# Layer 0's weight remainders made by accumulating DMA, with moved places of a mask, of recurrence results and of the first loads

## The diff under test

The low part of a weight piece is no longer a subtraction on GpSimd (12 of 16 pieces) or VectorE (4). ScalarE writes the high part, then its negative into `w0_lo`; a DMA issued by GpSimd then adds the raw weights from memory onto it. There are 8 pieces of 1,600 columns in place of 16 of 800. `down` and `up` wait for the pieces' DMAs. Beside that: the first windows, half of the first context and the small parameters are loaded on ScalarE's queue; only one head pair's windows are repaired on VectorE (the second pair reads `taps_d`); two of three early products move from VectorE to GpSimd; the mask of step 1 is made one group earlier on VectorE, ahead of `add_conv(2)` and `add_conv(3)`; and the last two recurrence results are divided, turned and added at the first groups of steps 5 and 6.

```diff
-Z_DVE = ((0, 0), (0, 1), (1, 0))
-PATCHED = 2
+Z_DVE = ((0, 1),)
+PATCHED = 1
-LOW0_AT = {0: (3,), 1: (4,), 2: (5,), 3: (6, 7), 4: (8,), 5: (9, 10), 6: (11,)}
+LOW0_AT = {0: (2,), 1: (3,), 2: (4,), 3: (5,), 4: (6,), 5: (7,)}
-LAST0_AT = {7: 12, 8: 13, 9: 14, 10: 15}
-HIGH0_AT = {0: (8, 9), 1: (10, 11), 2: (12, 13), 3: (14, 15)}
+HIGH0_AT = {0: (3,), 1: (4,), 2: (5,), 3: (6,), 4: (7,)}
-FIRST = {"stats": 2, "norm": 4, "logits": 5, "best": 6, "chosen": 6, "places": 7, "weights": 8, "gT": 8}
+FIRST = {"stats": 2, "norm": 4, "logits": 5, "best": 5, "chosen": 5, "places": 7, "weights": 8, "gT": 8}
+LAYER1_LATE = {"norm": 3, "logits": 4, "best": 5, "chosen": 5, "places": 5, "weights": 9, "gT": 6}
-WKV1 = {"kT": 0, "values": 1, "scan_b": 1, "scan_a": 2, "inv0": 3, "inv1": 4, "divided": 6, "y": 6, "stats2": 6}
-WKV1_LAST = {"kT": 1, "values": 2, "scan_b": 2, "scan_a": 3, "inv0": 4, "inv1": 6}
-LAST_Y = (NPAIR + 2, 0)
+WKV1 = {"kT": 0, "values": 1, "scan_b": 1, "scan_a": 2, "inv0": 3, "inv1": 6, "stats2": 6}
+WKV1_LAST = {"kT": 1, "values": 2, "scan_b": 2, "scan_a": 3, "inv0": 6, "inv1": 6}
+Y_BEHIND = {(NPAIR + 1, 0): 2, (NPAIR + 2, 1): 3}
...
         def waits_low0(engine, columns):
-            n = pieces0(columns)
-            engine.wait_ge(s0_lo, min(n, LOW_POOL))
-            if n > LOW_POOL:
-                engine.wait_ge(s0_last, n - LOW_POOL)
+            for i in range(-(-columns * L0 // W0)):
+                engine.wait_ge(s0_lo[i], 16)
...
-            sp.dma_start(small[:], small_d).then_inc(small_in, 16)
-            sp.dma_start(cr0[:, 0], ctx_rev[:, 0, 0]).then_inc(ctx_in[0], 16)
-            windows(0, 2, toep_in[0])
             sp.dma_start(cr0[:, 1], ctx_rev[:, 0, 1]).then_inc(ctx_in[1], 16)
-            windows(2, 2, toep_in[1])
             x_half(1)
             sp.wait_ge(taps_out, 16)
+            windows(2, 2, toep_in[1])
...
+            plain = bass.AP(conv_pad.tensor, 0, [[1, P], [PADROW, 2], [1, 2 * P]])
+            act.dma_start(tz[:, 0:2], plain).then_inc(toep_in[0], 16)
+            act.dma_start(cr0[:, 0], ctx_rev[:, 0, 0]).then_inc(ctx_in[0], 16)
+            act.dma_start(small[:], small_d).then_inc(small_in, 16)
...
-            def low0(m):
-                pool.wait_ge(s0_hi, m + 1)
-                at = bass.ds(m * PC0, PC0)
-                pool.tensor_tensor(w0_lo[:, at], w0_raw[:, at], w0_hi[:, at].bitcast(F32),
-                                   ALU.subtract).then_inc(s0_lo, 1)
+            def low0(i):
+                part = slice(i * W0 // L0, (i + 1) * W0 // L0)
+                pool.wait_ge(s0_neg, i + 1)
+                pool.dma_start(w0_lo[:, part], w0[:, part], accum_op=ALU.add).then_inc(s0_lo[i], 16)
...
-            def high0(m):
-                at = slice(m * PC0, (m + 1) * PC0)
-                act.wait_ge(w0_in[m * L0 // NP0], 16)
-                act.activation(w0_hi[:, at], w0_raw[:, at], ACT.Copy).then_inc(s0_hi, 1)
+            def high0(i):
+                part = slice(i * W0 // L0, (i + 1) * W0 // L0)
+                act.wait_ge(w0_in[i], 16)
+                act.activation(w0_hi[:, part], w0_raw[:, part], ACT.Copy).then_inc(s0_hi, 1)
+                act.wait_ge(s0_hi, i + 1)
+                act.activation(w0_lo[:, part], w0_hi[:, part].bitcast(F32), ACT.Copy, scale=-1.0).then_inc(s0_neg, 1)
...
-            def last0(m):
-                at = slice(m * PC0, (m + 1) * PC0)
-                dve.wait_ge(s0_hi, m + 1)
-                dve.tensor_tensor(w0_lo[:, at], w0_raw[:, at], w0_hi[:, at].bitcast(F32), ALU.subtract)\
-                    .then_inc(s0_last, 1)
```

More of the change, by code:

```diff
@@ L51 @@
 W0 = D0 + NB0 * C
-NP0 = 16
-PC0 = W0 // NP0
-LOW_POOL = 12
 L0 = 8
@@ L144 @@
 WEIGHED_AT = {5: (1,), 6: (2, 3), 7: (4, 5), 8: (6, 7), 9: (8,)}
-LOW0_AT = {0: (3,), 1: (4,), 2: (5,), 3: (6, 7), 4: (8,), 5: (9, 10), 6: (11,)}
+LOW0_AT = {0: (2,), 1: (3,), 3: (4,), 4: (5,), 5: (6,), 6: (7,)}
 Z_AT = {0: 13, 1: 14, 2: 15}
-LAST0_AT = {7: 12, 8: 13, 9: 14, 10: 15}
-HIGH0_AT = {0: (8, 9), 1: (10, 11), 2: (12, 13), 3: (14, 15)}
-FIRST = {"stats": 2, "norm": 4, "logits": 5, "best": 6, "chosen": 6, "places": 7, "weights": 8, "gT": 8}
+HIGH0_AT = {0: (3,), 1: (4,), 2: (5,), 3: (6,), 4: (7,)}
+FIRST = {"stats": 2, "norm": 4, "logits": 5, "best": 5, "chosen": 5, "places": 7, "weights": 8, "gT": 8}
 LATER = {"stats": 0, "norm": 2, "logits": 3, "best": 4, "chosen": 5, "places": 6, "weights": 7, "gT": 8}
 LAYER1 = {"stats": 0, "norm": 2, "logits": 3, "best": 4, "chosen": 4, "places": 5, "weights": 9, "gT": 6}
+LAYER1_LATE = {"norm": 3, "logits": 4, "best": 5, "chosen": 5, "places": 5, "weights": 9, "gT": 6}
 WKV0 = {"kT": 0, "values": 1, "scan_b": 1, "scan_a": 2, "inv0": 3, "inv1": 6, "divided": 7, "y": 8, "stats2": 7}
-WKV1 = {"kT": 0, "values": 1, "scan_b": 1, "scan_a": 2, "inv0": 3, "inv1": 4, "divided": 6, "y": 6, "stats2": 6}
-WKV1_LAST = {"kT": 1, "values": 2, "scan_b": 2, "scan_a": 3, "inv0": 4, "inv1": 6}
-LAST_Y = (NPAIR + 2, 0)
+WKV1 = {"kT": 0, "values": 1, "scan_b": 1, "scan_a": 2, "inv0": 3, "inv1": 6, "stats2": 6}
+WKV1_LAST = {"kT": 1, "values": 2, "scan_b": 2, "scan_a": 3, "inv0": 6, "inv1": 6}
+Y_BEHIND = {(NPAIR + 1, 0): 2, (NPAIR + 2, 1): 3}
 def routing(m):
-    return FIRST if m == 0 else LATER if m < NPAIR - 1 else LAYER1
+    return FIRST if m == 0 else LATER if m < NPAIR - 1 else LAYER1 if m <= NPAIR else LAYER1_LATE
 def recurrence(m):
@@ L353, in build @@
         setup_dve, setup_act = sem("setup_dve"), sem("setup_act")
-        s0_hi, s0_lo, s0_last = sem("s0_hi"), sem("s0_lo"), sem("s0_last")
+        s0_hi, s0_neg = sem("s0_hi"), sem("s0_neg")
+        s0_lo = [sem(f"s0_lo{i}") for i in range(L0)]
         s1_hi, s1_lo = sem("s1_hi"), sem("s1_lo")
@@ L379, in build @@
         block = es.enter_context(nc.Block())
-        def pieces0(columns):
-            return -(-columns // PC0)
         def waits_low0(engine, columns):
-            n = pieces0(columns)
-            engine.wait_ge(s0_lo, min(n, LOW_POOL))
-            if n > LOW_POOL:
-                engine.wait_ge(s0_last, n - LOW_POOL)
+            for i in range(-(-columns * L0 // W0)):
+                engine.wait_ge(s0_lo[i], 16)
         def outer(engine, v, t, signal):
@@ L405, in windows @@
             def windows(first, n, signal):
[L406 to L409, removed]
+                src = bass.AP(taps_d.tensor, first * (3 * P), [[1, P], [3 * P, n], [1, 2 * P]])
                 sp.dma_start(tz[:, first:first + n], src).then_inc(signal, 16)
@@ L621, in gating1 @@
                                    ALU.mult).then_inc(g_ok, 1)
+            z_of(0)
             rstd_q(0)
@@ L632, in _ @@
             z_of(10)
-            low0(1)
             rstd(0)
@@ L636, in _ @@
             xT_low(0)
-            low0(2)
+            low0(1)
             z_of(12)
@@ L643, in _ @@
                 p, at, rec = m - 2, routing(m), recurrence(m)
-                if (m, g) == LAST_Y:
-                    divided(NPAIR - 1)
-                if 0 < m < STEPS - 1 and g == at["stats"]:
+                if m > NPAIR and g == 0 and m - 3 < NPAIR:
+                    divided(m - 3)
+                if 0 < m <= NPAIR and g == at["stats"] or (m, g) in Y_BEHIND:
                     rstd(m + 1)
-                if 0 <= p < NPAIR - 1 and g == rec["divided"]:
+                if 0 <= p < 2 and g == rec["divided"]:
                     divided(p)
@@ L715, in _ @@
                 q_turned(b)
-            for m in range(4):
-                high0(m)
+            high0(0)
+            high0(1)
             def normed(n):
@@ L800, in _ @@
             turned(0)
-            high0(4)
-            high0(5)
             exp0(0)
-            high0(6)
-            high0(7)
+            high0(2)
             for q in range(QN + LAG - 1):
@@ L861, in conv @@
                 elif v < HPAIRS:
-                    pe.wait_ge(toep_in[2 if hp < 4 else 3], 16)
+                    pe.wait_ge(toep_in[1 if hp < 2 else 2 if hp < 4 else 3], 16)
                 by_vector = z_by_vector(v, t)
@@ L1053, in _ @@
                             gT(m + 1)
-                if (m, g) == LAST_Y:
-                    yT(NPAIR - 1)
+                if (m, g) in Y_BEHIND:
+                    yT(Y_BEHIND[m, g])
                 for k in CONV_AT.get(q, ()):
@@ L1064, in _ @@
                     down(q - LAG)
-                if q < QN and 0 <= p < NPAIR - 1 and g == QS[m + 1] - QS[m] - 1:
+                if q < QN and 0 <= p < 2 and g == QS[m + 1] - QS[m] - 1:
                     yT(p)
@@ L1112, in _ @@
             patch(0)
-            dve.wait_ge(ctx_in[0], 16)
-            outer(dve, 0, 0, z_dve)
             dve.wait_ge(ctx_in[1], 16)
             outer(dve, 0, 1, z_dve)
-            patch(1)
-            outer(dve, 1, 0, z_dve)
             stats_q(1)
@@ L1362, in _ @@
                         weights0(n)
-                    if m > 0 and g == at["stats"] and (m, g) != LAST_Y:
+                    if 0 < m <= NPAIR and g == at["stats"]:
```

(12 more changed lines are left out.)

## The computation

```python
x = x + jnp.tanh(g_xattn[0]) * _L0_xattn_ref(ctx_2048, ctx_2048, _layernorm(x, axis=-1), L0_xattn_ssm_kernel, L0_xattn_D, 8)
x = x + jnp.tanh(g_ffn[0]) * _L0_ffn_ref(_layernorm(x, axis=-1), L0_ffn_w_gate, L0_ffn_w_shared_up, L0_ffn_w_shared_down, L0_ffn_w_up, L0_ffn_w_down)
x = x + jnp.tanh(g_xattn[1]) * _L1_xattn_ref(8, 128, 256, L1_xattn_time_decay, L1_xattn_time_first, _layernorm(x, axis=-1), ctx_2048)
x = x + jnp.tanh(g_ffn[1]) * _L1_ffn_ref(_layernorm(x, axis=-1), L1_ffn_gate_weight, L1_ffn_w_gate, L1_ffn_w_up, L1_ffn_w_down, L1_ffn_w_shared_gate, L1_ffn_w_shared_up, L1_ffn_w_shared_down)
```

## Where the time went without the edit

| what | value |
|---|---|
| median of 3 runs | 353.69 us (352.68 to 353.93) |
| the profiled execution | 353.46 us, span 351.4 us |
| TensorE (PE) busy | 329.7 us, 94% |
| GpSimd (POOL), VectorE (DVE), ScalarE (ACT) busy | 222.3, 219.8, 167.5 us |
| PE, idle from 0 to 20 us | 9.4 us |
| PE, 80 to 100 us | 16.47 us busy, mean granted clock 0.83 |
| PE, 230 to 290 us | 55.67 us busy, mean granted clock 1.00 |

### Profiler output for the unedited kernel

The page is one execution under the profiler, slowest core; times in us unless marked ns, Lnnn a source line. Parts: engine busy times, 40 slices in busy tenths (PEclk is TensorE's granted clock), DMA queues, the critical chain, the costliest instruction groups (busy, mean ns, idle before and its releaser), DMA issues.

```text
span 351.4 us, 6931 instructions
## 1 busy us (share of the span) xinstructions
PE 329.7 (94%) x2596; PEld 320.6 (91%) x2596; DVE 219.8 (63%) x441; ACT 167.5 (48%) x284; POOL 222.3 (63%) x223
## 2 busy tenths in 40 slices
PE   0999999995999999999999999998989799999996
PEld 0788789995999999999999999998989799999996
DVE  3999997567372656987588663878148733522353
ACT  2460294541256249643776449563775236332222
POOL 3698799993997366927496667987674443324210
PEclk9999999998799999999999999999999999999999
DMA  6996000217333203221246641213021122031200
GB/s 196 374 415 258 0 2 0 86 44 253 114 97 85 62 0 99 63 60 32 72 148 187 209 143 49 62 60 70 11 59 33 60 60 65 17 103 39 53 30 30
DMA packets 25712, 33.38 MB, mean 95 GB/s; under 512 B 3984, under 2 KB 22352, under 8 KB 25680
## 3 DMA queue, kind: packets, MB, share of 16 engines
q1 hardware_dynamic: 25648, 32.93, 30.1%
q10 hardware_dynamic: 32, 0.02, 0.0%
HBM read 31.57 MB, written 1.37 MB: 94 GB/s over the span
## 4 chain that ended last, share of the span: by engine, by line
PE 73%; issue 7%; DVE 7%; POOL 6%; ACT 5%; DMA 1%; SPq 0%; DVEq 0%; ACTq 0%; POOLq 0%
PE U L974 36%; PE DN L1007 21%; PE U L880 3%; PE U L882 3%; PE U L883 3%; PE M L843 3%; POOL hT_lo L575 2%; DMA tz<-in_conv_pad 1%; PE DN L880 1%; PE DN L882 1%; PE DN L883 1%; PE M L927 1%; POOL xT_lo L557 1%; ACT hT_hi L784 1%; DVE sil L1249 1%
## 5 line engine op out<-in xcount | busy, mean ns | idle before, releaser
L974 PE MATMUL U<-xT_hi,w_hi 128*128 128x256 f32 x488 | 128.2, 285 | 0.0
L974 PE MATMUL U<-xT_hi,w_lo 128*128 128x256 f32 x488 | 126.2, 281 | 0.0
L575 POOL TENSOR_TENSOR hT_lo<-av,hT_hi 128x512 fp32r<-128x512 f32 x55 | 75.4, 1371 | 61.9 <-ACT hT_hi L784 61.7
L974 PE MATMUL U<-xT_lo,w_hi 128*128 128x256 f32 x488 | 97.2, 281 | 0.0
L974 PEld LDWEIGHTS U<-xT_hi,w_hi 128*128 128x128 f32 x488 | 92.7, 190 | 0.6
L974 PEld LDWEIGHTS U<-xT_hi,w_lo 128*128 128x128 f32 x488 | 92.7, 190 | 0.2
L974 PEld LDWEIGHTS U<-xT_lo,w_hi 128*128 128x128 f32 x488 | 74.8, 189 | 0.0
L784 ACT ACTIVATE hT_hi<-av 128x512 fp32r<-128x512 f32 x60 | 37.9, 632 | 70.7 <-PE DN L1007 70.5
L1007 PE MATMUL DN<-w_hi,hT_hi 128*128 128x256 f32 (+1 forms) x248 | 65.0, 294 | 2.5 <-DVE xs L1264 2.5
L1249 DVE TENSOR_TENSOR sil<-G,U 128x512 f32<-128x512 f32 x44 | 30.0, 681 | 56.0 <-PE U L974 55.8
L1007 PE MATMUL DN<-w_lo,hT_hi 128*128 128x256 f32 (+1 forms) x248 | 62.4, 284 | 0.0
(11 more groups left out here) (145 smaller groups left out, 467.4 us busy)
## 6 DMA issues: line engine op xcount, KB each, us to landing
G<-gate_rows SPq DMA_DIRECT2D x136, 64.0 KB, 2.0
w_raw<-in_w SPq DMA_DIRECT2D x8, 800.0 KB, 14.2
w_raw<-in_w SPq DMA_DIRECT2D x10, 512.0 KB, 3.9
G<-gate_rows SPq DMA_DIRECT2D x16, 128.0 KB, 3.1
xs<-in_x SPq DMA_DIRECT2D x2, 512.0 KB, 5.5
tz<-taps_with_d SPq DMA_DIRECT2D x1, 1024.0 KB, 9.7
ct<-in_ctx_t SPq DMA_DIRECT2D x4, 256.0 KB, 4.9
out_x<-xs SPq DMA_DIRECT2D x8, 128.0 KB, 1.8
```

The lines of the kernel that those rows point to most:

```text
L575: pool.tensor_tensor(hT_lo[:, q % 2], av[:, q % AVR], hT_hi[:, q % 2].bitcast(F32), ALU.subtract).then_inc(hT_lo_ok, 1)
L974: mm = pe.matmul(dst, w[:, col + t * step:col + t * step + P], xp[:, n % 2, t, :], start=(i == 0), stop=(i == len(parts) - 1))
```

## Measured

Slower: a run takes 2.0% more time than it did.

The change made the kernel slower: 360.24 us (median of 4 runs, 359.25 to 361.42) against 353.40 us (352.68 to 353.93) for the kernel before on the same chip. The ratio is 1.0196, 95% interval 1.0151 to 1.0241. The profiled execution took 359.33 us with a span of 357.6 us, 6.2 us more than the span before.

What follows compares the result with a forecast made beforehand. TensorE bounds almost the whole span, so only its waits can give time back: 353.7 - 1.5 - 2.5 - 0.5 - 1.0 = 348.2, with some taken back 348.8 us, range 344.5 to 354.5.

Steps and rivals of the forecast that it cites:

- The first loads: Kernel start: windows' load first on ScalarE's queue and product on GpSimd start the first matmul earlier; -1.5 us.
- The second mask: Mask ahead of two additions: 1.3 of TensorE's 3.5 us wait, plus part of the slow stretch behind; together -2.5 us.
- The low parts: Twelve GpSimd subtractions, 22.6 us in all, become DMA issues; one stands ahead of a product around 45 us; -0.5 us.
- ScalarE's negations: Eight negations added on ScalarE for the low parts, claimed to fit into its idle time.
- Layer 1: Recurrence's results move behind more urgent work, winning about 1 of TensorE's 2.5 us wait for sums.
- The way to the other side: Accumulating transfers take 14.2 us; second lands about 6 us late; clock fall some 3 us; near 358 us; 0.15 slower.

## Afterwards

### Why the prediction was wrong

**The main cause.** No part of the change won time; each took one wait away and set up another. Put alone into the kernel before, the early mask costs 0.70%, the accumulating transfers 0.61%, the first loads 0.38% and layer 1's new order 0.23%: 1.92% as a sum, against 1.96% for the whole change. That the two agree is luck, for the parts do not add. The mask and the accumulation together cost 0.75%, not 1.31%; and layer 1's order cost about 0.8 us alone, lost 1.5 us of the span in the whole change, and 2.7 us in the whole change with the low parts subtracted again. In the changed kernel's own trace the largest piece is the 2.9 us between 73 and 113 us, where gate rows (the experts' gates, loaded by SyncE and multiplied in by GpSimd) landed in 7.0 us in place of 2.0 us, GpSimd waited 5.7 us for them and TensorE 3.6 us behind GpSimd.

Point by point:

- **The first loads, forecast as 1.5 us won; alone they cost 0.38%, about 1.3 us.** The step that failed: that the first matmul waits for the tap windows' load alone, so that it would start about 0.9 + 0.8 us earlier. The windows did land earlier (at 5.3 us, not 8.0 us). But VectorE works in program order and takes the statistics of `xs` ahead of the repair. Three loads that had been issued behind that of `xs` now went out on ScalarE's queue from 0.81 us on, and the second half of `xs` followed 1.9 us sooner; the load of the first half ended at 7.6 us, not 4.6 us, and the first matmul started at 10.76 us, not 9.44 us. (With this part alone: 8.0 us and 11.21 us.) A load had been sped up by slowing the one that stood ahead of it. Which of the loads beside it slowed it was not separated.
- **The second mask, forecast as 2.5 us won; alone it costs 0.70%, about 2.5 us.** The step that failed: the forecast took the wait for the mask as set by the mask's place behind two additions, and counted the sigmoid's first operation as 2.07 us of work. That operation took 0.22 us where GpSimd computed nothing beside it (with the accumulating transfers alone); the rest was a wait for GpSimd, which worked without a gap until 0.09 us before the operation's end. Put so that it began 5.1 us ahead of the end of that row, in place of 2.0 us, it lasted 5.23 us: the mask was no earlier, and the two additions, needed by TensorE as well, now stood behind it. In the trace this cost 1.7 us between the logits of steps 1 and 2 (the router's matmuls, at 71.03 and 108.61 us in the kernel before); the rest of that execution's loss had arisen by 46 us, ahead of anything the mask touches, and the interval of the 0.70% (0.44% to 0.96%) has room for both. With the operation, an addition of 1, made by ScalarE, the same early mask took the kernel to 351.72 us (ratio 0.9950, 0.9932 to 0.9969), against 356.15 us for the mask alone; 3.0 us of the difference lie between those logits. So it is this operation that turned the early mask into a loss. That the early place wins time by itself is not shown: with the addition on ScalarE and the mask in its old place, the reciprocal behind it could start at 79.5 us in place of 81.7 us by the rows of the kernel before, an estimated 2.2 us sooner, and that was not run. In the whole change the operation took only 0.41 us, because GpSimd had waited 3.5 us for gate rows and was then in a single multiplication that ended at 78.60 us. There TensorE waited 0.4 us for the mask and 1.7 us for the additions, much as forecast, and within 20 us the wait behind the gate rows took more than that back.
- **The low parts, forecast as 0.5 us won; alone they cost 0.61%, about 2.2 us.** The forecast was right that TensorE hardly waits for GpSimd's subtractions, and that the pieces land in time: the median was 8.2 us, and no wait of TensorE in the profile is put down to one. The step that failed: it did not ask what else is on the DMA engines at that time, and priced a late piece, but not a late gate row. The accumulating queue's packets took 36.8 us of all 16 engines at 178 GB/s, and from 50 to 80 us the engines' busy share was 0.74 to 0.96, where the kernel before had 0.01 to 0.24; the gate rows were late beside it. That the accumulation delays them is shown both ways: they landed in 6.4 us with it alone, and in 2.0 us in the changed kernel with the low parts subtracted again. How much of it is the bytes, and how much the slower rate of an accumulation, was not separated. The late rows pushed back layer 1's first loads too, which stand behind them in SyncE's program (85.8 us in place of 82.0, of which 1.8 us had been lost before); these loads then ran beside the next gate rows, and the wait of 5.7 us was for those. The forecast that ScalarE's negations fit into its idle time did not hold (it was busy for 9.9 of each 10 us from 50 to 70 us), but no new wait of TensorE is put down to ScalarE.
- **Layer 1, forecast as 1.0 us won; alone it costs 0.23%, about 0.8 us.** The waits for the sums did go. The step that failed: that the work put ahead of the results was the more urgent. The second half of the inverse had been put behind the sums and the norm's statistics, so the divided result came later and TensorE waited 2.3 us for it, and 2.1 us for gates. In the whole change the granted clock fell behind these waits (0.83 from 250 to 260 us, 1.00 with the part alone), and the loss was 1.5 us.
- **The way to the other side** was named as late pieces and a fall of the clock, 358 us. The time came out near it by luck, for the mechanism was another: the rows beside the pieces were late, not the pieces.
- **Rivals that fell.** That layer 1's first loads, late behind the additions, stand ahead of the gate rows: with these loads two groups later TensorE's wait of 3.6 us went, but the kernel still took 359.08 us; and with the mask back in its old place they started as late as in the whole change. So they hand the delay on, and do not start it. That the accumulation alone makes the loss: without it the changed kernel still took 359.10 us.

On the common engines, the Trainium skill, page "DMA: Bandwidth & Descriptors", section "Issuing engines are not separate DMA queues", says that transfers issued by ScalarE, SyncE or GpSimd run on the same 16 engines and interleave. The trace agrees: with loads moved to ScalarE's queue the load of `xs` on SyncE's ended 3.0 us later, and beside transfers of GpSimd's queue SyncE's gate rows landed in 7.0 us in place of 2.0 us.

### What to carry to other kernels

A long duration in a row may be a wait in disguise: compare the same operation where its neighbours are idle (0.22 us here, against 2.07 and 5.23 us) before pricing what its move will win. Ahead of moving work to the DMA engines, list the small transfers that are waited for in that stretch: here it was they that came late. And when a load is put beside another, look at which of the two the engine needs first in its own program order. Before a loss in one trace is put down to an edit, look where in the span it arises: 1.2 us of one loss here arose ahead of anything the edit touches.

### What the runs showed of the hardware

VectorE's operation with a scalar, from one tile in on-chip memory to another, was held up by GpSimd's work. In five executions such an operation ended 0.09 us after an unbroken row of GpSimd's work: 81.54 us after 81.45 us in the kernel before, 82.91 after 82.82 with the mask alone, 80.80 after 80.71 with mask and accumulation, 81.51 after 81.42 with the addition moved to ScalarE, and 83.32 after 83.23 in the changed kernel. It is not always held to the end of a row: at 46.70 us in the kernel before, the same operation took 0.78 us and ended 0.09 us after one operation of GpSimd's (47.39 us), although GpSimd's next began at 47.35 us. What decides whether it gets in between two operations was not found. The reciprocal took 0.94 or 0.95 us each time, also at 76.33 us while GpSimd worked through it.

The Trainium skill, page "SBUF — State Buffer", section "Who interferes with whom", says that VectorE in a two-port mode and GpSimd share a port pair as an exclusive lock, that whoever issues first has it for the whole instruction and the other blocks fully, and that an operation with a scalar can enter such a mode. The trace agrees, and goes further: the page speaks of one instruction, while here VectorE was once held over four of GpSimd's in a row, 5.23 us.

An accumulating transfer of 800 KB landed in 7.0 to 12.6 us (median 8.2), and its queue's rate was 178 GB/s of the engines' time, against 294 GB/s for the ordinary queue of the same execution. With these transfers, layer 1's first loads landed in 9.5 us in the median, not 4.7.
